# The last step of two layer norms, written on ScalarE instead of VectorE

## The chip, the cores and the metric

The kernel runs on one core of a Trainium2 chip. The core has TensorE (PE, with its weight loads shown as PEld), VectorE (DVE), ScalarE (ACT), GpSimd (POOL) and SyncE (SP), each with its own stream of instructions; they meet at semaphores. The metric is the device time of one execution in microseconds (us). Durations of single instructions are in nanoseconds (ns) where that is said.

## The reference, cut to what matters

The input `x` is 8 batches of 375 frames with 128 features. A context window of five frames gives 371 rows of 256 features in each batch, then attention with 16 heads, then a mixture of 16 experts with a shared one. Both layer norms have no gain and no offset:

```python
def _layernorm(x, axis=-1, eps=1e-05):
    m = jnp.mean(x, axis=axis, keepdims=True)
    v = jnp.var(x, axis=axis, keepdims=True)
    return (x - m) / jnp.sqrt(v + eps)

h = _L0_tok_ref(x, ...)                      # five-frame projection, relu, batch norm
h = h + _L0_attn_ref(_layernorm(h), ...)     # causal attention, 16 heads of 16
h = h + _L0_ffn_ref(_layernorm(h), ...)      # 16 experts, 4 chosen for a row, one shared
```

The value of a layer norm can be had in two ways that differ only in rounding: (x - mean) * r, or x * r + (-mean * r), where r is (v + eps) to the power -0.5.

## The kernel before, in words

The work on attention is a pipeline over the 8 batches. A function `steps` calls `step(s, p, F, M, X, R)` on every engine for s from -2 to 7; four flags say which stages run in a step. F is the front of batch s+2 (projection, first layer norm, queries, keys and values), M finds the maxima of the scores of batch s+1, X computes the exponentials, weighs the values and ends with the second layer norm of batch s, and R chooses experts for batch s-1. The steps with s = -2 and -1 only fill the pipeline and are called the first and second filling step here. The steps with s = 0 to 7 are called the first to the eighth step. The third to the sixth are the two passes of a hardware loop of two steps (`Fori`); the others are written out. Only from the third step on does POOL send rows to the experts (`send`, an indirect DMA of about 1 us of POOL), and F is off in the seventh and eighth steps.

Inside a step each engine runs a loop over the 16 heads h, and a piece of F, M, X or R stands at a fixed head. Nothing is scheduled by a planner on these engines: what is written first is issued first, and an instruction that waits holds all behind it on its engine. A table `WORK` gives the two PSUM banks of `work` in turn to the pieces; a piece may start only when the former user of its bank has been read (`evac`).

A batch has 371 rows, kept as three tiles of 128, 128 and 115 rows (t = 0, 1, 2), each 256 wide.

The first layer norm runs at heads 2 to 8. DVE reads the projection (`conv_evac`, L1012 and L1016), POOL adds the shift of the batch norm (`shift`, L1331) and a bias (`add_bias`, L1339), DVE takes mean and variance (`ln1_stats`, L1022 to L1026), POOL raises the variance to -0.5 (`inverse_deviation`, L1344), DVE writes the normalised tile `n1` (`ln1_norm`, L1031), PE transposes it (`transpose_n1`, L565), ACT copies the transpose (`copy_n1T`, L786). Head 5 on DVE has `ln1_norm(1)` ahead of `normalise(0)` (L1062 and L1064), whose end frees the bank that `transpose_n1(0)` writes.

The second layer norm ends a step. DVE adds the output projection to the residual and takes mean and variance (`residual`, L1072 to L1078), POOL computes the power for three tiles (L1344), DVE writes three normalised tiles into `n2s` (`ln2_norm`, L1083). In the next step, PE transposes them at head 2 (`transpose_n2`, L458).

ACT's stream in a step starts with the DMA of the next frames `xT` (L826), then for each head the exponentials of that head's scores (`exponentials`, L777). PE may write the scores of the next head only once the exponentials of this head have been read from the one bank `ex` (two banks in the eighth step). POOL masks the exponentials of each head with two selects (`mask`, L1322 and L1325), and after four masked heads PE weighs the values (`weigh_values`, L541), and ACT copies the result (`copy_raw`, L781). The step ends on ACT with three copies of values (`values`, L810).

After the eighth step all engines turn to the experts: PE transposes rows (L702), ACT copies them (L875), PE multiplies (L709), ACT applies silu (L884).

## Time and profile before

| | |
|---|---|
| median of 3 runs | 821.74 us (821.2 to 825.09) |
| the profiled execution | 819.21 us, of which its span 817.1 us |
| TensorE busy | 614.4 us, 75% of the span |
| VectorE busy | 508.8 us, 62% |
| ScalarE busy | 277.1 us, 34% |
| GpSimd busy | 406.1 us, 50% |
| granted clock of TensorE, mean | 0.891 of full speed |

The span runs from the first to the last instruction. A busy share says how much of it an engine was at work, and not whether the work was waited for. In a line of a timeline, the first number is when an instruction starts, the second how long it takes, and what stands in square brackets is how long its engine had been idle and what ended that.

### The profile page before, as it was taken

How to read it: one execution, taken by the hardware profiler on the slowest of the kernel's cores; microseconds unless marked ns; L12 is line 12 of the kernel's file. 1: busy time of each engine (PE TensorE's matmuls, PEld its weight loads, DVE VectorE, ACT ScalarE, POOL GpSimd, SP SyncE). 2: the span in 40 equal slices, each digit the busy share in tenths (PEclk: the TensorE clock that was granted, in tenths of full speed). 3: DMA queues.
4: the chain of work that ended last, by engine and by line, in shares of the span. 5: the costliest groups of instructions: out<-in, count | busy, mean ns of one | idle time of the engine just before them, and what ended most of it. 6: DMA issues, size and time to landing. Idle time of an engine off the chain costs nothing.

```text
span 817.1 us, 16399 instructions
## 1 busy us (share of the span) xinstructions
PE 614.4 (75%) x4011; PEld 438.6 (54%) x4012; DVE 508.8 (62%) x1806; ACT 277.1 (34%) x596; POOL 406.1 (50%) x643
## 2 busy tenths in 40 slices
PE   4837599999979979889786769799989989890000
PEld 3424365656546556565454347587777777770000
DVE  3318476796867848778674236367777777782432
ACT  0201245363543524435443424233333333330000
POOL 3303153545838738477473655415555555552221
PEclk9759899999999989999998769999999999995555
DMA  4082745619266392672842743844444444417652
GB/s 143 28 126 26 123 57 82 99 46 156 74 120 128 88 138 75 104 147 74 133 109 105 305 137 112 240 116 144 153 141 140 150 136 147 150 50 225 237 203 79
DMA packets 87267, 103.07 MB, mean 126 GB/s; under 512 B 13987, under 2 KB 77374, under 8 KB 86832
## 3 DMA queue, kind: packets, MB, share of 16 engines
q1 hardware_dynamic: 70576, 72.85, 38.8%
q0 software_dynamic: 11840, 24.98, 9.5%
q10 hardware_dynamic: 4800, 4.65, 2.1%
q8 instruction: 21, 0.34, 0.2%
q14 instruction: 30, 0.25, 0.1%
HBM read 59.30 MB, written 44.73 MB: 127 GB/s over the span
## 4 chain that ended last, share of the span: by engine, by line
PE 50%; issue 14%; DMA 10%; POOL 10%; DVE 8%; SPq 4%; ACT 3%; POOLq 0%; DVEq 0%
PE ex L709 13%; PE pv L721 6%; PE work L557 5%; PE work L702 4%; PE pv L541 4%; DMA Ks<-qk_scratch 3%; PE work L578 3%; POOL expert_rows L1311 3%; SPq L338 2%; DMA qk_scratch<-qkp 2%; DMA yc<-results 2%; POOL total L1415 2%; PE ex L527 2%; ACT P L777 2%; PE mx L716 2%
## 5 line engine op out<-in xcount | busy, mean ns | idle before, releaser
L1400 POOL DMA_INDIRECT results<-scaled,place_i x108 | 106.4, 985 | 110.5 <-issue 58.5
L709 PE MATMUL ex<-w,rowsT 128*128 (+1 forms) x528 | 138.1, 384 | 0.3 <-ACT rowsT L875 0.3
L777 ACT ACTIVATE P<-ex 128x742 f32<-128x742 f32 x120 | 94.7, 789 | 70.5 <-PE ex L529 67.4
L1311 POOL DMA_INDIRECT expert_rows<-n,row_i x96 | 101.6, 1058 | 32.5 <-issue 22.3
L709 PEld LDWEIGHTS ex<-w,rowsT 128*128 128x128 f32 x528 | 90.6, 191 | 9.4 <-issue 0.7
L1004 DVE TENSOR_REDUCE nmax<-mx 128x1 f32<-128x371 f32 x128 | 68.7, 536 | 36.9 <-PE mx L501 33.3
L1322 POOL TENSOR_SCALAR_AFFINE_SELECT P<-P 128x256 f32<-128x256 f32 x128 | 52.8, 413 | 68.7 <-ACT P L777 67.9
L875 ACT ACTIVATE rowsT<-work 128x256 f32<-128x256 f32 x132 | 50.6, 384 | 92.9 <-PE work L702 86.1
L721 PE MATMUL pv<-w,hiddenT 128*128 (+1 forms) x264 | 79.4, 383 | 0.0
L1173 DVE COPY hiddenT<-mx 128x128 f32<-128x128 f32 x132 | 38.5, 291 | 57.6 <-PE mx L716 57.6
L557 PE MATMUL work<-convw,xT 128*128 128x256 f32 (+1 forms) x240 | 62.7, 414 | 6.8 <-DVE u L1012 6.8
L702 PE MATMUL work<-ident,rows 128*128 128x128 f32 x264 | 51.2, 277 | 21.1 <-issue 13.7
L541 PE MATMUL pv<-P,V 128*32 128x371 f32 (+2 forms) x768 | 52.2, 409 | 12.7 <-POOL P L1325 12.4
L884 ACT ACTIVATE silu<-ex 128x128 f32<-128x128 f32 x132 | 36.7, 278 | 66.5 <-PE ex L709 66.5
L500 PE MATMUL mx<-mask_bf,ident_bf 128*128 128x115 bf16 x128 | 29.3, 229 | 38.7 <-DMA Ks<-qk_scratch 20.2
L702 PEld LDWEIGHTS work<-ident,rows 128*128 128x128 f32 x264 | 35.4, 142 | 38.6 <-issue 20.4
L557 PEld LDWEIGHTS work<-convw,xT 128*128 128x128 f32 (+1 forms) x240 | 47.7, 207 | 14.8 <-DVE u L1012 7.2
L1344 POOL TENSOR_TENSOR rstd<-mv,neg_half 128x1 f32<-128x1 f32 (+1 forms) x48 | 28.2, 589 | 55.2 <-DVE mv L1078 53.7
L1007 DVE TENSOR_REDUCE nmax<-mx 128x1 f32<-128x256 f32 x128 | 53.0, 414 | 0.0
L1204 DVE TENSOR_SCALAR scaled<-pv,factor 128x256 f32<-128x256 f32 x108 | 52.2, 483 | 0.4 <-PE pv L721 0.2
L578 PE MATMUL work<-n1T,wqkv 128*128 128x371 f32 x128 | 47.4, 497 | 0.6 <-ACT n1T L786 0.5
L500 PEld LDWEIGHTS mx<-mask_bf,ident_bf 128*128 128x128 bf16 x128 | 13.2, 103 | 62.3 <-DVE nmax L1004 33.7
(189 smaller groups left out, 1297.7 us busy)
## 6 DMA issues: line engine op xcount, KB each, us to landing
rows<-expert_rows SPq DMA_DIRECT2D x132, 134.5 KB, 2.1
qk_scratch<-qkp SPq DMA_DIRECT2D x16, 556.5 KB, 5.1
Qs<-qk_scratch SPq DMA_DIRECT2D x96, 92.8 KB, 3.7
Ks<-qk_scratch SPq DMA_DIRECT2D x96, 92.8 KB, 5.6
yc<-results SPq DMA_DIRECT2D x16, 512.0 KB
w<-w_in SPq DMA_DIRECT2D x3, 2176.0 KB, 14.5
yc<-results SPq DMA_DIRECT2D x8, 460.0 KB
expert_rows<-n SPq DMA_DIRECT2D x24, 134.5 KB
```

Of the source, the lines that this page charges most:

```text
L541: mm = pe.matmul(pv[32 * j:32 * j + VW, g % 2, q0:T], V[p][:, kt, h, :], probs, start=(kt == 0), stop=(kt == NT - 1))
L557: mm = pe.matmul(w[0:ROWS[t], 0:D], xT[:, 128 * t + c:128 * t + c + ROWS[t]], convw[:, c, :], start=(c == 0), stop=(c == CONTEXT - 1))
L578: mm = pe.matmul(w[:, 0:T], wqkv[:, c, qk, 128 * half:128 * (half + 1)], n1T[:, c, 0:T], start=(c == 0), stop=(c == KC - 1))
L702: mm = pe.transpose(work[:, u % 2, 128 * c:128 * (c + 1)], rows[:, u, 128 * c:128 * (c + 1)], ident[:])
L709: mm = pe.matmul(ex[:, u % 2, 0:2 * HID], rowsT[:, u % 2, 128 * c:128 * (c + 1)], w13[:, c, bass.ds(e, 1), :].rearrange("p a h -> p (a h)" ...
L721: pe.matmul(pv[:, u % 2, 0:D], hiddenT[:, u % 2, :], w2[:, bass.ds(e, 1), :].rearrange("p a d -> p (a d)") if e is not None else w2[:, 0, ...
L777: nc.scalar.activation(P[:, h % 8, :, :], scores_bank(h, M)[:, :, 0:T], ACT.Exp).then_inc(exp_done, 1)
L1004: nc.vector.tensor_reduce(nmax[:, 2, h:h + 1], mx[:, 0, 0:T], AX.X, ALU.max, negate=True).then_inc(mxa_done, 1)
L1007: nc.vector.tensor_reduce(nmax[:, 1, h:h + 1], mx[:, 1, 128:384], AX.X, ALU.max, negate=True).then_inc(mxb_done, 1)
L1311: nc.gpsimd.indirect_dma_start(out=expert_rows, out_offset=bass.IndirectOffsetOnAxis(ap=row_i[0:ROWS[t], n:n + 1], axis=0), in_=n2[0:ROWS[ ...
L1322: nc.gpsimd.affine_select(out=blocks, in_=blocks, pattern=[[0, 2], [1, 128]], compare_op=ALU.is_ge, fill=0.0, base=0, channel_multiplier=-1)
L1400: nc.gpsimd.indirect_dma_start(out=results, out_offset=bass.IndirectOffsetOnAxis(ap=place_i[:, u:u + 1], axis=0), in_=scaled[:, u, :], in_ ...
```

## The change

The normalised tiles of both layer norms are written by ACT as `Identity` activations with a scale and a bias for each row, in place of DVE's subtract and multiply. The scale is r as before. The bias is -mean * r; POOL computes it with one more instruction per tile (`shift1`, `shift2`), right behind the power, and waits for the power first. Two semaphores, `norm1_ready` and `norm2_ready`, tell ACT that a tile's bias is there. The 48 instructions of DVE go (24 of each norm), 48 come on ACT and 48 on POOL.

```diff
@@ ScalarE, in step @@
+                def ln1_norm(t):
+                    r, n = ROWS[t], NT * f + t
+                    act.wait_ge(norm1_ready, n + 1)
+                    nc.scalar.activation(n1[0:r, t, :], hcur[0:r, t, :], ACT.Identity, bias=shift1[0:r, t:t + 1],
+                                         scale=rstd[0:r, t:t + 1]).then_inc(n1_ready, 1)
+
+                def ln2_norm(t):
+                    r, n = ROWS[t], NT * s + t
+                    act.wait_ge(norm2_ready, n + 1)
+                    nc.scalar.activation(n2s[p][0:r, t, 0:D], resid[0:r, bass.ds(n, 1), :].rearrange("p a d -> p (a d)"),
+                                         ACT.Identity, bias=shift2[0:r, t:t + 1],
+                                         scale=rstd2[0:r, t:t + 1]).then_inc(n2_ready, 1)
...
                     if R and h == 9:
                         choice_exponentials(s)
+                    if F and 4 <= h < 7:
+                        ln1_norm(h - 4)
                     if F and 6 <= h < 9:
                         copy_n1T(h - 6)
...
                 if F:
                     values(1)
                     values(2)
+                if X:
+                    for t in range(NT):
+                        ln2_norm(t)
@@ VectorE, in step @@
-                def ln1_norm(t):
-                    n = NT * f + t
-                    dve.wait_ge(rstd_ready, n + 1)
-                    nc.vector.tensor_scalar(n1[0:ROWS[t], t, :], hcur[0:ROWS[t], t, :], mv[0:ROWS[t], t, 0:1],
-                                            rstd[0:ROWS[t], t:t + 1], ALU.subtract, ALU.mult).then_inc(n1_ready, 1)
...
-                    if F and 4 <= h < 7:
-                        ln1_norm(h - 4)
                     if X and h == 5:
                         normalise(0)
...
-                if X:
-                    for t in range(NT):
-                        ln2_norm(t)
@@ GpSimd, in step @@
-                def inverse_deviation(t, chain, moments, out, n, ready):
+                def inverse_deviation(t, chain, moments, out, shift, n, ready, both):
+                    r = ROWS[t]
                     pool.wait_ge(chain, 3 * n + 3)
-                    nc.gpsimd.tensor_tensor(out[0:ROWS[t], t:t + 1], moments[0:ROWS[t], t, 1:2], neg_half[0:ROWS[t]],
+                    nc.gpsimd.tensor_tensor(out[0:r, t:t + 1], moments[0:r, t, 1:2], neg_half[0:r],
                                             ALU.pow).then_inc(ready, 1)
+                    wait_apart(pool, ready, n + 1)
+                    nc.gpsimd.tensor_scalar(shift[0:r, t:t + 1], moments[0:r, t, 0:1], out[0:r, t:t + 1], -1.0,
+                                            ALU.mult, ALU.mult).then_inc(both, 1)
```


On ACT, the turn from one step to the next. The rows are those of the turn from the first step to the second, written out of the loop. `V` are the values of the front, `xT` the next frames, `P` the exponentials. Before:

```order
L810 ACTIVATE V<-work 128x16x16 [waits v_mm_ready]
L810 ACTIVATE V<-work 115x16x16 [waits v_mm_ready]
L826 DMA xT<-xT_in 128x375 [waits conv_ready]
L777 ACTIVATE P<-ex 128x742 [waits ex_ready] x3
L761 ACTIVATE n2T<-work 128x371 [waits n2t_ready]
```

Now, where `n_0` is the tile of the second norm, `resid` its input, and `shift` and `rstd` its bias and scale:

```order
L826 ACTIVATE V<-work 128x16x16 [waits v_mm_ready]
L826 ACTIVATE V<-work 115x16x16 [waits v_mm_ready]
L801 ACTIVATE n_0<-resid,shift,rstd 128x256 [waits norm2_ready] x2
L801 ACTIVATE n_0<-resid,shift,rstd 115x256 [waits norm2_ready]
L842 DMA xT<-xT_in 128x375 [waits conv_ready]
L780 ACTIVATE P<-ex 128x742 [waits ex_ready] x3
L764 ACTIVATE n2T<-work 128x371 [waits n2t_ready]
```

The three norms stand between the last values and everything of the next step, so that its DMA of frames and its first exponentials are issued behind a wait for POOL.

On ACT, heads 4 to 8 of the second step. `n1T` is the copy of the transposed tile, `oT_raw` the copy of weighed values. Before:

```order
L777 ACTIVATE P<-ex 128x742 [waits ex_ready]
L781 ACTIVATE oT_raw<-pv 128x371 [waits pv_ready]
L777 ACTIVATE P<-ex 128x742 [waits ex_ready] x2
L786 ACTIVATE n1T<-work 128x2x128 [waits n1t_ready]
L777 ACTIVATE P<-ex 128x742 [waits ex_ready]
L786 ACTIVATE n1T<-work 128x2x128 [waits n1t_ready]
L777 ACTIVATE P<-ex 128x742 [waits pv_ready,ex_ready]
```

Now, where `n` is the tile of the first norm:

```order
L780 ACTIVATE P<-ex 128x742 [waits ex_ready]
L795 ACTIVATE n<-hcur,shift,rstd 128x256 [waits norm1_ready]
L784 ACTIVATE oT_raw<-pv 128x371 [waits pv_ready]
L780 ACTIVATE P<-ex 128x742 [waits ex_ready]
L795 ACTIVATE n<-hcur,shift,rstd 128x256 [waits norm1_ready]
L780 ACTIVATE P<-ex 128x742 [waits ex_ready]
L795 ACTIVATE n<-hcur,shift,rstd 115x256 [waits norm1_ready]
L789 ACTIVATE n1T<-work 128x2x128 [waits n1t_ready]
L780 ACTIVATE P<-ex 128x742 [waits ex_ready]
L789 ACTIVATE n1T<-work 128x2x128 [waits n1t_ready]
```

One norm stands behind the exponentials of each of heads 4, 5 and 6, and each waits for POOL; the copy of weighed values and the exponentials of heads 5, 6 and 7 stand behind them.

On POOL, heads 3 to 5 of the first step. `rstd` is the power, `hcur` the input of the norm, `resid` the residual, `P` the masks. Before:

```order
L1344 TENSOR_TENSOR rstd<-mv,neg_half 128x1 [waits ln_chain]
L1322 AFFINE_SELECT P<-P 128x2x128 [waits exp_done]
L1325 AFFINE_SELECT P<-P 128x128
L1331 TENSOR_TENSOR hcur<-u,bn_shift 115x256 [waits bn_ready]
L1339 TENSOR_TENSOR resid<-hcur,vec 115x256 [waits h_ready]
L1344 TENSOR_TENSOR rstd<-mv,neg_half 128x1 [waits ln_chain]
L1322 AFFINE_SELECT P<-P 128x2x128 [waits exp_done]
L1325 AFFINE_SELECT P<-P 128x128
L1344 TENSOR_TENSOR rstd<-mv,neg_half 115x1 [waits ln_chain]
```

Now, where `shift` is the bias:

```order
L1348 TENSOR_TENSOR rstd<-mv,neg_half 128x1 [waits ln_chain]
L1351 TENSOR_SCALAR shift<-mv,rstd 128x1 [waits rstd_ready]
L1325 AFFINE_SELECT P<-P 128x2x128 [waits exp_done]
L1328 AFFINE_SELECT P<-P 128x128
L1334 TENSOR_TENSOR hcur<-u,bn_shift 115x256 [waits bn_ready]
L1342 TENSOR_TENSOR resid<-hcur,vec 115x256 [waits h_ready]
L1348 TENSOR_TENSOR rstd<-mv,neg_half 128x1 [waits ln_chain]
L1351 TENSOR_SCALAR shift<-mv,rstd 128x1 [waits rstd_ready]
L1325 AFFINE_SELECT P<-P 128x2x128 [waits exp_done]
L1328 AFFINE_SELECT P<-P 128x128
L1348 TENSOR_TENSOR rstd<-mv,neg_half 115x1 [waits ln_chain]
L1351 TENSOR_SCALAR shift<-mv,rstd 115x1 [waits rstd_ready]
```

Behind each power stands one more small instruction with a wait for the power, and the masks of the next head come after it.

## Rows read from the trace of the kernel before

**Rows 1.** The page: busy time, share of the span and instructions of each engine.

```profile
PE 614.4 (75%) x4011; PEld 438.6 (54%) x4012; DVE 508.8 (62%) x1806; ACT 277.1 (34%) x596; POOL 406.1 (50%) x643
```

**Rows 2.** The chain that ended last, third step: start us, us, what.

```profile
209.74 0.58 POOL rstd L1344
...
211.01 0.37 DVE o L1064
```

**Rows 3.** Groups by shape: busy us, mean ns | idle before, releasers.

```profile
L795 ACT ACTIVATE qkp<-work,qkb 128x371 bf16<-128x371 f32 x32 | 18.3, 571 | 30.9 <-PE work L578 30.9
...
L781 ACT ACTIVATE oT_raw<-pv 128x371 f32<-128x371 f32 x32 | 15.3, 477 | 51.0 <-PE pv L541 51.0
...
L1344 POOL TENSOR_TENSOR rstd<-mv,neg_half 128x1 f32<-128x1 f32 x32 | 18.2, 570 | 47.4 <-DVE mv L1078 47.3
```

**Rows 4.** Groups by shape, POOL alone.

```profile
L1277 POOL TENSOR_SCALAR cols<-cols 128x2 f32<-128x2 f32 x1 | 0.2, 239 | 0.9 <-DMA cols<-cols_in 0.9
```

**Rows 5.** Timeline, turn from the third step to the fourth: start us, us.

```profile
243.52 1.26 DVE L1083 TENSOR_SCALAR n<-resid,mv,rstd 128x256 f32 x3
...
243.69 0.65 POOL L1344 TENSOR_TENSOR rstd<-mv,neg_half 115x1 f32<-115x1 f32 x1 [1.02 <-DVE mv L1078]
243.73 0.39 ACT L810 ACTIVATE V<-work 115x256 f32<-115x256 f32 x1 [1.18 <-PE work L585]
...
244.48 0.79 ACT L777 ACTIVATE P<-ex 128x742 f32<-128x742 f32 x1 [0.37 <-PE ex L529]
...
246.03 0.79 ACT L777 ACTIVATE P<-ex 128x742 f32<-128x742 f32 x1 [0.76 <-PE ex L529]
```

**Rows 6.** Timeline, turn from the second step to the third.

```profile
191.73 0.65 POOL L1344 TENSOR_TENSOR rstd<-mv,neg_half 115x1 f32<-115x1 f32 x1 [0.65 <-DVE mv L1078]
...
193.17 0.79 ACT L777 ACTIVATE P<-ex 128x742 f32<-128x742 f32 x1 [0.80 <-PE ex L529]
```

**Rows 7.** Timeline, turn from the fourth step to the fifth.

```profile
298.44 0.54 DVE L1004 TENSOR_REDUCE nmax<-mx 128x1 f32<-128x371 f32 x1 [3.18 <-issue]
...
300.28 0.79 ACT L777 ACTIVATE P<-ex 128x742 f32<-128x742 f32 x1 [4.17 <-PE ex L529]
```

**Rows 8.** Timeline, turn from the sixth step to the seventh.

```profile
399.95 0.65 POOL L1344 TENSOR_TENSOR rstd<-mv,neg_half 115x1 f32<-115x1 f32 x1 [1.02 <-DVE mv L1078]
...
400.55 0.79 ACT L777 ACTIVATE P<-ex 128x742 f32<-128x742 f32 x1 [0.17 <-PE ex L529]
```

**Rows 9.** Timeline, turn from the seventh step to the eighth.

```profile
440.81 0.79 ACT L777 ACTIVATE P<-ex 128x742 f32<-128x742 f32 x1 [2.81 <-PE ex L529]
...
442.54 0.65 POOL L1344 TENSOR_TENSOR rstd<-mv,neg_half 115x1 f32<-115x1 f32 x1 [0.65 <-DVE mv L1078]
...
443.85 0.85 PE L458 MATMUL work<-ident,n 128*128 128x128 f32 x3 [1.70 <-DVE n L1083]
```

**Rows 10.** Timeline, from the last step to the experts.

```profile
487.48 0.66 ACT L875 ACTIVATE rowsT<-work 128x256 f32<-128x256 f32 x2 [5.98 <-PE work L702]
...
487.71 0.65 POOL L1344 TENSOR_TENSOR rstd<-mv,neg_half 115x1 f32<-115x1 f32 x1 [0.39 <-DVE mv L1078]
```

**Rows 11.** Timeline, heads 3 to 8 of the third step.

```profile
204.79 0.74 POOL L1339 TENSOR_TENSOR resid<-hcur,vec 128x256 f32 x1 [0.18 <-POOL hcur L1331]
...
213.12 0.79 ACT L777 ACTIVATE P<-ex 128x742 f32<-128x742 f32 x1 [0.73 <-PE ex L529]
...
215.08 0.30 POOL L1325 TENSOR_SCALAR_AFFINE_SELECT P<-P 128x128 f32<-128x128 f32 x1
...
215.52 1.44 PE L541 MATMUL pv<-P,V 128*32 128x371 f32 x24
```

**Rows 12.** Granted clock of stretches: engines' busy us (x instructions), PEclk, DMA share, GB/s.

```profile
212.00:215.00 3.00, 3.00 (x16) 2.00 (x16) 2.74 (x12) 1.56 (x3) 2.76 (x6) 0.50 0.12 46
```

**Rows 13.** Timeline of DVE alone, fourth step.

```profile
258.08 0.80 DVE L1031 TENSOR_SCALAR n<-hcur,mv,rstd 128x256 f32<-128x256 f32 x1
```

**Rows 14.** The chain in the second filling step.

```profile
68.39 0.32 DVE n L1031
```

13 lines of the change are left out of this document (5 added, 8 removed).

## The prediction

> **What bounds the kernel now.** I read the page first: no engine is full. TensorE is busy 75% of the span, DVE 62%, POOL 50% and ACT 34% [rows 1]. So taking 48 instructions from the busier DVE and giving them to the idle ACT is worth what the waits around them say, not the difference in load. I then read the chain that ended last, one step at a time, and for its stretches the timeline, turn by turn. The reader is to see three kinds of stretch: a stretch in which PE works without a gap; heads 0 to 8 of the third to sixth steps, where POOL is without a gap (masks, sends, adds, powers) and the chain passes through its power, through DVE's normalisation of the outputs and back to PE [rows 2, 11]; and the turns between steps, where PE, ACT and POOL wait for each other in a ring (scores, exponentials, scores).
>
> **Prices.** DVE loses 48 instructions of about 0.41 us (three of them in a row take 1.26 [rows 5]), about 20 us of busy time. ACT gets 48: a copy of 256 elements takes 0.39 us [rows 5], and one pointer operand adds 571 - 477 = 94 ns at 371 elements [rows 3]; the norm has two, so 0.39 + 0.19 = 0.58 us, 28 us in all. POOL gets 48 small instructions. The nearest row is its multiply-type instruction on two elements a partition, 0.24 us [rows 4], with 0.18 us between an instruction and one that waits for it [rows 11]: 0.42 us each. The bounds are 0.24 (no gap) and 0.57 + 0.18 = 0.75 (as dear as the power [rows 3]).
>
> The Trainium skill (ScalarE: Activation LUTs, What ACT_TABLE_LOAD costs) gives 186 ns plus 0.833 ns an element, and about 93 ns for each pointer operand, an estimate of 0.585 us for this norm; the trace's own pair of rows gives the same step. The skill's rules for kernel authors on that page advise VectorE over ScalarE for adds and multiplies, which speaks against this change; the rows only bear it out by 0.17 us an instruction.
>
> **The turns between steps.** Before, the last power of a step ends and DVE writes the third norm, while ACT goes on at once to the next step. After, ACT's stream has the third norm in front of the next frames and the exponentials of head 0. The norm can start at the end of the power plus 0.42 for the bias and 0.05 to get across. From the start of ACT's last instruction of a step to that of the first exponentials it took 244.48 - 243.73 = 0.75 us [rows 5], so the exponentials start 1.22 us after the end of the power at the earliest.
>
> - Third to fourth step: power ends 244.34, exponentials 245.56 for 244.48, +1.1 [rows 5]. Head 1 also waited for DVE's maxima before (1.55 us from head to head, where others take 1.38), so +0.9 to 1.1 goes on. I take 1.0. The fifth to sixth turn looks the same: 1.0.
> - First to second step: its numbers give 0.0, since PE waits for keys there. Second to third: power ends 192.38, exponentials 193.60 for 193.17, +0.4 [rows 6].
> - Fourth to fifth, the loop's branch: DVE starts its maxima after 3.18 us of nothing that the profile shows, and head 1's exponentials wait for that until 300.28 [rows 7]. DVE reaches the branch earlier by three norms, 1.26 less overlap, so -1.2. ACT's own lateness of about 1.1 stays inside that wait.
> - Sixth to seventh: power ends 400.60; no frames are loaded, so about 0.95 after it, 401.55 for 400.55: +1.0 [rows 8].
> - Seventh to eighth: ACT had run three heads ahead before the norms were due, from 440.81; now head 0 waits until about 444.1. PE writes head 2 behind that (about 445.4) and only then transposes the second norm, which was at 443.85 [rows 9]: +1.5.
> - Last step to the experts: POOL's three powers were bunched behind sends, so two biases come ahead of the last power and one behind. The power ends about 488.6, the norm starts about 489.0, and the first copy of rows starts at about 489.5 for 487.48 [rows 10]: +2.0.
>
> Sum of the turns: 0 + 0.4 + 1.0 - 1.2 + 1.0 + 1.0 + 1.5 + 2.0 = 5.7 us. Queued behind each waiting norm on ACT are the frames, the exponentials, so the masks on POOL and PE's next scores.
>
> **Heads 3 to 8.** In the third to sixth steps POOL is without a gap up to the mask of head 7, which ends at 215.38, and PE starts to weigh the values at 215.52 [rows 11]. Three biases come ahead of it: 3 x 0.42 - 0.14 = 1.1 us a step, 4.4 in four. ACT's waits for POOL run beside this: copy, exponentials of head 6 and 7 come up to 1.7 late (head 7 about 214.9 for 213.12, all counted from the start of the step), but the values wait for POOL's mask longer than that. For the same reason an earlier `normalise(0)` on DVE (it stood behind the power of 209.74 to 210.32 and ended at 211.38 [rows 2]; it could be 0.7 earlier) gains nothing. In the first two steps POOL sends nothing; I take 0.2 each, an estimate between 0 and the 1.1 of a loaded step: 0.4.
>
> **Filling steps.** In the second one DVE is the chain, and two norms of 0.32 us stand on it, one of them at 68.39 [rows 14]: -0.6. In the first, the last tile gets a bias, and a norm that is dearer: +0.1.
>
> **TensorE's clock.** In heads 6 to 8 of the third step the granted clock is 0.50, the lower of the levels, 1.2 GHz [rows 12], behind a wait in which PE did nothing. The turns now leave such waits too. I take 0.5 us for each of the three longest, third to fourth, fifth to sixth and sixth to seventh: 1.5. Bounds: nothing, and 1.2 us at each of eight places.
>
> **The sum.** 5.7 + 4.4 + 0.4 - 0.5 + 1.5 = 11.5 us. The profiled span goes from 817.1 to 828.6, its execution from 819.2 to 830.7. The median of the runs shown is 821.7, 2.5 above the profiled one; I add the same sum to it: 833.2. With a bias of 0.24 us the four loaded steps give 2.2 and the turns 1.1 less, and without the clock 11.5 - 2.2 - 1.1 - 1.5 = 6.7: 828.4. With 0.75 us the steps give 4.0 more and the turns 2.3 more, two of the biases at the last turn 0.6 on top: 11.5 + 4.0 + 2.3 + 0.6 = 18.4: 840.
>
> **Rivals.**
> - *Dearer, 840 to 845.* The bias costs as much as the power, or the clock falls at every turn and in the weighing of values. For it: both are POOL instructions with two inputs of one element; against it: the cheap row is of the same kind of instruction. The place is POOL's gapless stretch; it decides from 0.6 us a bias.
> - *Mostly hidden, about 825.* The waits at the turns are taken back later in the step, where PE waits for DVE's maxima at heads 10 and 11, or for keys from memory; the loaded heads keep half. 11.5 becomes about 3. For it: PE does wait at the first two turns for keys. Against it: the chain passes through the exponentials and POOL on most other turns.
> - *Faster, about 816.* DVE is what is late. Price: 1.2 at the loop's branch, 0.6 in the filling step, and at six steps the outputs of head group 0 normalised up to 0.7 earlier, with PE behind it: 4.2 at most. Together -6.0. It decides if POOL's bias costs under 0.1 us or finds gaps; the chain shows POOL's power itself on it [rows 2].
> - *POOL gets faster, 828.4.* One norm on DVE took 0.80 us instead of about 0.41 [rows 13], at a time when POOL was at work, so the two may hold each other up, and on ACT they no longer would. If each of the 12 first norms of the four loaded steps held POOL for 0.40 us, the move gives back 12 x 0.40 = 4.8 us: 833.2 - 4.8 = 828.4. Against it: most of these norms took 0.41 us. The Trainium skill (SBUF — State Buffer, SBUF: two separate sides) says that some instructions of DVE and those of POOL take one pair of ports in turn, each for a whole instruction, and that ACT never waits there; by that rule this case would come about.
> - *It doesn't do what it says:* ACT gets the norms in any case; nothing to weigh.
>
> **How the numbers follow.** Two times within 0.5% (4.1 us, 817.6 to 825.9) can't be told apart here. Forecast 833.2: 0.50. POOL faster: 0.05. Dearer: 0.18. Hidden: 0.20, in the band of no change. Faster: 0.07. So slower 0.73, same 0.20, faster 0.07. The range 822 to 843 leaves out the faster case, a part of the hidden and the end of the dearer one.
>
> **What would show it.** In the profile after: DVE busy about 489 us, ACT about 305, POOL about 418. At the turn from the third step to the fourth, the exponentials start 1.2 us after the end of the last power; at the loop's branch DVE's idle time stays 3.2 us but starts earlier; the first copy of rows comes about 1.5 us after the last power began. POOL's chain shows the bias at about 0.24 us with 0.18 idle ahead of it. The prediction is wrong if the exponentials of head 0 don't wait for the third norm, if POOL shows gaps before the mask of head 7, or if a later wait of PE in the same steps shrinks by what the turn added.

## The result, and the profile after

The changed kernel takes 845.93 us (843.99 to 850.17), where the kernel before took 822.16 us in the same runs: a ratio of 1.029, with a 95% interval of 1.024 to 1.034. It is slower by 24 us. The forecast was 833.2 us, with a range up to 843, so the sign was right and the size wrong by a factor of two.

The page of the changed kernel; its lines are the span, the busy time of each engine, and in tenths over 40 slices the clock granted to TensorE:

```profile
span 842.2 us, 16507 instructions
...
PE 629.5 (75%) x4011; PEld 447.4 (53%) x4012; DVE 493.1 (59%) x1758; ACT 300.8 (36%) x644; POOL 416.9 (50%) x691
...
PEclk9758799999799988998999758799999999995555
```

Against [rows 1], DVE lost 15.7 us, ACT gained 23.7 and POOL 10.8, each a little less than forecast (20, 28 and 12). PE does the same work and is busy 15 us longer: its mean granted clock fell from 0.891 to 0.871. The groups by shape give the prices of what was added (busy us, mean ns, then the idle time ahead):

```profile
L1351 POOL TENSOR_SCALAR shift<-mv,rstd 128x1 f32<-128x1 f32 x32 | 8.9, 278 | 4.9 <-POOL rstd L1348 3.3
...
L795 ACT ACTIVATE n<-hcur,shift,rstd 128x256 f32<-128x256 f32 x16 | 9.6, 600 | 72.4 <-POOL shift L1351 72.4
```

The bias takes 0.28 us and 0.2 us of waiting ahead of it (0.42 was taken for both), the norm 0.60 us (0.58 was taken). So no price was far off. The 72.4 us say that ACT stands idle behind the bias in 16 places.

**Two measures** serve for all kernels below. The 128 exponentials of scores are the beat of the program. The *growth* of a stretch is how much longer it took than in the kernel before: *inside* a step from the exponentials of head 0 to those of head 15, and at a *turn* from there to the next step's head 0 (after the last step to the first copy of rows, L875 and L896). The *lost clock* is 1 minus the granted clock, summed over the stretch: 1.7 us of it is 3.4 us at 1.2 GHz instead of 2.4. Both come from one execution each.

| changed kernel, growth in us | first | second | third | fourth | fifth | sixth | seventh | eighth |
|---|---|---|---|---|---|---|---|---|
| inside the step | 0.3 | -0.2 | 3.0 | 3.6 | 3.0 | 2.8 | -0.1 | -1.5 |
| at the turn behind it | 0.9 | 0.6 | 0.8 | 1.1 | 0.8 | 1.2 | 3.2 | 1.9 |

With 0.5 us before the first step that makes 21.8 us (the tenths are rounded), and 3.3 more come in the experts. Half of the loss, 12.4 us, lies inside the third to sixth steps. Lost clock in these four (each with the turn behind it) is 18.8 us, where it was 10.2 before.

**Inside a loaded step.** The timeline of the third step after (start, duration, engine; in brackets the idle time and what ended it), to be held against [rows 11]:

```profile
212.38 0.26 POOL L1351 TENSOR_SCALAR shift<-mv,rstd 128x1 f32<-128x1 f32 x1 [0.20 <-POOL rstd L1348]
...
212.68 0.60 ACT L795 ACTIVATE n<-hcur,shift,rstd 128x256 f32<-128x256 f32 x1 [2.87 <-POOL shift L1351]
...
214.01 0.49 PE L530 MATMUL ex<-Qs,Ks 99*128 99x371 bf16 x1 [0.50 <-ACT P L780]
...
217.21 0.49 PE L530 MATMUL ex<-Qs,Ks 99*128 99x371 bf16 x1 [1.03 <-ACT P L780]
...
217.80 0.29 POOL L1328 TENSOR_SCALAR_AFFINE_SELECT P<-P 128x128 f32<-128x128 f32 x1
...
218.86 2.66 PE L544 MATMUL pv<-P,V 128*32 128x371 f32 x24
```

PE starts to weigh the values at 218.86, for 215.52 before; this step began 2.1 us late, so 1.3 us were lost up to there, for 1.1 in the forecast. But the path is not the forecast's. POOL's mask of head 7, which was to be what PE waits for last, ends at 218.09, only 0.6 us later in the step than before, and PE starts 0.77 us behind it (0.14 before). PE came to the scores of head 8 late, at 217.21, since they waited for ACT's exponentials of head 7, and these stood behind ACT's third norm, which waited for POOL's bias:

```profile
215.61 0.60 ACT L795 ACTIVATE n<-hcur,shift,rstd 115x256 f32<-115x256 f32 x1 [1.66 <-POOL shift L1351]
...
216.38 0.78 ACT L780 ACTIVATE P<-ex 128x742 f32<-128x742 f32 x1
```

Over the four loaded steps the mask of head 7 ends 0.6, 1.4, 1.5 and 1.3 us later in the step than before, and the weighing starts 1.3, 1.8, 2.1 and 1.7 us later.

In the third step the weighing then takes 2.66 us instead of 1.44, and the exponentials of head 9 come 3.0 us late, counted from the start of the step. The granted clock (the column behind the busy times) tells why:

```profile
212.00:215.00 3.00, 2.03 (x10) 1.06 (x11) 2.06 (x8) 1.27 (x2) 2.57 (x6) 0.61 0.00 0
215.00:218.00 3.00, 1.97 (x11) 1.19 (x9) 1.38 (x6) 1.82 (x4) 2.59 (x7) 0.50 0.13 46
218.00:221.00 3.00, 3.00 (x26) 1.43 (x27) 1.96 (x13) 1.15 (x2) 2.60 (x5) 0.50 0.26 95
221.00:224.00 3.00, 3.00 (x29) 1.83 (x22) 1.41 (x5) 1.75 (x4) 0.70 (x2) 0.69 0.18 47
```

Before, 3 us ran at the lower level [rows 12]; now it is some 10 us, and PE has waits of 0.7, 0.5 and 1.0 us in it.

**A turn.** Third to fourth step, PE, ACT and POOL, against [rows 5]:

```profile
248.40 0.55 POOL L1348 TENSOR_TENSOR rstd<-mv,neg_half 115x1 f32<-115x1 f32 x1 [0.55 <-DVE mv L1093]
...
248.71 1.57 ACT L801 ACTIVATE n<-resid,shift,rstd 128x256 f32 x3
...
249.47 0.22 PE L503 MATMUL mx<-mask_bf,ident_bf 128*128 128x115 bf16 x1 [1.07 <-DMA Ks<-qk_scratch]
...
250.30 0.79 ACT L780 ACTIVATE P<-ex 128x742 f32<-128x742 f32 x1
```

The exponentials start 1.35 us after the end of the last power (248.95), for 1.2 forecast. But PE waits too, for the transfer of the keys `Ks`, which it did not in [rows 5], and its scores are not ready before 250.17. Two things are late at once here; no instruction of the change touches that transfer.

### The profile page after: what moved, and what is told of

It is laid out like the page before. It is cut to its first block, busy times and chain, and to the rows that moved or that the text cites. A ratio compares the mean times of both kernels' runs of the same rounds, so it can differ in the third digit from the quotient of the medians.

```text
span 842.2 us, 16507 instructions
## 1 busy us (share of the span) xinstructions
PE 629.5 (75%) x4011; PEld 447.4 (53%) x4012; DVE 493.1 (59%) x1758; ACT 300.8 (36%) x644; POOL 416.9 (50%) x691
## 4 chain that ended last, share of the span: by engine, by line
PE 49%; issue 12%; POOL 12%; DVE 9%; DMA 8%; ACT 4%; SPq 3%; POOLq 0%; DVEq 0%; ACTq 0%
PE ex L712 14%; PE pv L724 7%; PE pv L544 4%; PE work L705 4%; PE work L581 3%; PE work L560 3%; POOL expert_rows L1314 3%; DMA Ks<-qk_scratch 2%; DMA yc<-results 2%; ACT P L780 2%; POOL P L1325 2%; PE mx L719 2%; SPq L341 2%; POOL total L1422 2%; PE ex L530 2%
## 5 line engine op out<-in xcount | busy, mean ns | idle before, releaser
L712 PE MATMUL ex<-w,rowsT 128*128 (+1 forms) x528 | 140.2, 389 | 1.9 <-ACT rowsT L896 1.9
L896 ACT ACTIVATE rowsT<-work 128x256 f32<-128x256 f32 x132 | 50.5, 384 | 86.9 <-PE work L705 81.6
L705 PE MATMUL work<-ident,rows 128*128 128x128 f32 x264 | 51.8, 279 | 19.7 <-issue 13.3
L544 PE MATMUL pv<-P,V 128*32 128x371 f32 (+2 forms) x768 | 55.9, 432 | 11.6 <-POOL P L1328 11.5
L530 PE MATMUL ex<-Qs,Ks 99*128 99x371 bf16 x120 | 42.2, 351 | 19.6 <-ACT P L780 19.0
L1027 DVE TENSOR_REDUCE nmax<-mx 128x1 f32<-128x128 f32 x128 | 36.6, 286 | 26.4 <-PE mx L513 24.3
```

Source lines behind the costliest of these rows:

```text
L530: pe.matmul(ex[:, 0, 0:T], k[:, h, 0:128], q[:, h, 0:T], start=True, stop=True)
L544: mm = pe.matmul(pv[32 * j:32 * j + VW, g % 2, q0:T], V[p][:, kt, h, :], probs, start=(kt == 0), stop=(kt == NT - 1))
L705: mm = pe.transpose(work[:, u % 2, 128 * c:128 * (c + 1)], rows[:, u, 128 * c:128 * (c + 1)], ident[:])
L712: mm = pe.matmul(ex[:, u % 2, 0:2 * HID], rowsT[:, u % 2, 128 * c:128 * (c + 1)], w13[:, c, bass.ds(e, 1), :].rearrange("p a h -> p (a h)" ...
```

## The experiments

Each run was timed beside the kernel before. The ratio is to that, with its 95% interval. "Inside" is the growth inside the third to sixth steps, with the lost clock of these steps in parentheses (10.2 in the kernel before); "turns" is the sum of the growth at the seven turns other than seventh to eighth, which has its own column. "Moved" says whether the kernel declares the two new tiles, which comes up in the last group.

| kernel | ratio | inside (lost clock) | turns | 7th to 8th | moved |
|---|---|---|---|---|---|
| the change | 1.029 (1.024 to 1.034) | 12.4 (18.8) | 7.2 | 3.2 | yes |
| second norm only | 1.020 (1.017 to 1.023) | 2.7 (11.9) | 8.2 | 6.5 | yes |
| first norm only | 1.019 (1.015 to 1.023) | 13.0 (18.4) | 3.2 | 3.5 | yes |
| bias only, unread | 1.021 (1.018 to 1.024) | 11.7 (18.8) | 3.8 | 3.2 | yes |
| change + fillers at heads 6 to 8 | 1.025 (1.020 to 1.029) | 3.9 (5.1) | 7.5 | 6.4 | yes |
| change, no bias | 1.012 (1.008 to 1.017) | 0.2 (6.8) | 6.5 | 5.9 | yes |
| change, bias on DVE | 1.019 (1.014 to 1.024) | 0.4 (6.5) | 8.8 | 6.4 | yes |
| before, adds late | 0.989 (0.986 to 0.992) | -6.6 (3.4) | -0.3 | 0.0 | no |
| change, adds late | 1.018 (1.012 to 1.024) | 0.6 (8.5) | 8.7 | 6.5 | yes |
| change, norms later on ACT | 1.028 (1.023 to 1.034) | 14.5 (18.8) | 3.5 | 0.0 | yes |
| before, second norms later | 1.003 (1.000 to 1.005) | -1.5 (8.5) | 0.1 | 3.3 | no |
| before, adds and norms later | 1.000 (0.997 to 1.003) | -4.5 (3.4) | -0.2 | 3.2 | no |
| change, adds and norms later | 1.016 (1.011 to 1.021) | 2.6 (8.5) | 3.9 | 3.7 | yes |
| before + fillers | 1.005 (1.002 to 1.007) | -4.9 (3.4) | 6.7 | 1.2 | no |
| change + same fillers | 1.030 (1.025 to 1.036) | 3.3 (8.5) | 13.6 | 3.2 | yes |
| before, adds late + fillers | 1.000 (0.997 to 1.003) | -7.7 (3.4) | 6.5 | 0.0 | no |
| before, adds late, bias unread | 1.009 (1.006 to 1.013) | 1.3 (8.5) | 6.3 | 3.3 | yes |
| before, tiles only | 1.009 (1.005 to 1.012) | 0.8 (6.8) | 3.1 | 3.7 | yes |
| change, tiles in old places | 1.030 (1.025 to 1.034) | 12.0 (18.8) | 7.3 | 6.3 | no |

### Which part: one norm, the other, or POOL alone

The first theory was that two parts add up: the first norm costs inside the steps and the second at the turns, both through ACT's queue.

Second norm only: `ln1_norm` goes back to DVE, and its bias away.

```diff
-inverse_deviation(h - 3, ln_chain, mv, rstd, shift1, NT * f + h - 3, rstd_ready, norm1_ready)
+inverse_deviation(h - 3, ln_chain, mv, rstd, shift1, NT * f + h - 3, rstd_ready, None)   # None: power only
```

> Only the second layer norm's scaling moves to ScalarE with a POOL bias; the first stays a DVE instruction and its POOL code is that of before. Theory (the loss has two parts: the loaded heads 3 to 8, where the first norm sits, cost about 3 us a step and 13 us in all, and the turns with the run into the experts cost about 8 us): about 830 us, 7 to 10 us over before, with heads 3 to 8 of the third step within 0.5 us of before. Rival A (the turns start the half-clock stretches, so that the loaded heads pay for the second norm): 838 or more, and the third step's heads 3 to 8 still lose 2 us or more. Rival B (the second norm is hidden and only the first costs): within 2 us of before.

First norm only: the same for `ln2_norm`.

```diff
-inverse_deviation(t, ln2_chain, mv2, rstd2, shift2, NT * s + t, rstd2_ready, norm2_ready)
+inverse_deviation(t, ln2_chain, mv2, rstd2, shift2, NT * s + t, rstd2_ready, None)
```

> Only the first layer norm's scaling moves to ScalarE with a POOL bias; the second stays on DVE. Theory (two parts that add up): about 836 us, 13 to 16 us over before, the exponentials of the third step 3 us late by head 9 as in the changed kernel and the turns as before. Rival A (the two parts are not additive, each needs the other's delay): under 830 us. Rival B (all of the loss belongs to the second norm): within 2 us of before.

Bias only: POOL as in the change, the norms on DVE as before.

```diff
+wait_apart(pool, ready, n + 1)
+nc.gpsimd.tensor_scalar(shift[0:r, t:t + 1], moments[0:r, t, 0:1], out[0:r, t:t + 1], -1.0,
+                        ALU.mult, ALU.mult).then_inc(both, 1)
```

> Both norms stay on DVE as before, and POOL makes the six biases a step all the same; nothing reads them, so the kernel's output is that of before. It prices POOL's six extra instructions (0.28 us and a gap of 0.2 us each) without any queue of ScalarE behind them. Theory (the loss comes from ScalarE's queue being held, not from POOL's own work): 823 to 827 us, 1 to 5 us over before, since the powers of the second and third row tile come 0.45 and 0.9 us later for the turn, and the masks a little later. Rival (POOL's work delays masks, sends and powers, and that is the loss): 832 us or more.

Measured: 837.2, 838.5 and 838.8 us. The places came out about as expected: the first norm carries nearly all of the growth inside the loaded steps (13.0 against 2.7), and the turns grow more with the second. The sizes did not. The second norm alone was to give about 830, with heads 3 to 8 of the third step within 0.5 us of before; that step grew by 2.2 us, which is rival A's sign. The first norm alone was to leave the turns as they were, and they grew by 3.2 us and, into the eighth step, 3.5. And the third run felled the theory: POOL's instructions alone, with nothing behind them, cost 17 us, where 1 to 5 were expected, and inside the loaded steps they cost 11.7 us, where the change costs 12.4. So nearly as much is lost there with no norm in ACT's queue.

### Whether the clock carries it

Fillers: products whose result nobody reads, where PE would wait in the loaded heads.

```diff
+def filler(t):
+    w = bank("n1t", t)
+    for _ in range(4):
+        pe.matmul(w[:, 256:512], ident_bf[:], mask_bf[:, :, :].rearrange("p a c -> p (a c)"), start=True, stop=True, ...)
...
+if F and X and h in (7, 8): filler(h - 6)     # ahead of exp_scores(h)
+if F and X and h == 6: filler(0)              # ahead of transpose_n1(0)
```

> The changed kernel with 12 more TensorE products a step in the six steps that have both an entering batch and exponentials: four 128x256 bf16 products (about 0.11 us each at the full clock) into unused columns of the bank of the n1 transpose, ahead of the transpose of head 6 and ahead of the score products of heads 7 and 8, where TensorE otherwise waits. They add work and remove only TensorE's idle stretches. Theory (the loaded heads lose most of their 3 us a step because the waits there let TensorE's clock fall to half for 9 us instead of 3): the granted clock at heads 6 to 9 of the third step goes back towards 1, and the kernel comes 4 to 8 us under the changed kernel, 838 to 842 us. Rival (the time goes into the waits themselves, and the low clock only accompanies them): the same 846 us or up to 6 us more, since the extra products are then added to TensorE's work.

Measured: 841.4 us, 4.5 under the change, just inside the theory's 4 to 8. Two stretches of the third step, to be held against those of the change above:

```profile
212.00:215.00 3.00, 2.20 (x21) 1.50 (x19) 2.56 (x10) 1.27 (x2) 2.61 (x6) 1.00 0.00 0
215.00:218.00 3.00, 1.67 (x15) 1.01 (x14) 1.30 (x6) 1.80 (x4) 2.58 (x6) 1.00 0.12 46
```

The clock stays at the upper level through waits of PE (0.7 and 1.3 us in this step), and the growth inside the four steps falls from 12.4 to 3.9 us although PE has 48 more products. In all four, PE now starts to weigh the values within 0.1 us of the end of POOL's mask of head 7: with the clock up, the mask is what it waits for last. So by this run 3.9 us are the waits, near the 4.4 of the forecast, and 8.5 us came with the low clock that followed them. The whole kernel got only half of this: the turn into the eighth step went from 3.2 to 6.4.

### Whether POOL is the bound in the loaded heads

The new theory: POOL has no idle time in heads 3 to 9 of the loaded steps, so what is added there moves the masks, and the rest follows.

No bias: ACT waits for the deviation alone and takes the mean as bias, and POOL's instruction goes (its lines are not shown), so that the kernel leaves out -mean * r.

```diff
-act.wait_ge(norm1_ready, n + 1)
-nc.scalar.activation(n1[...], hcur[...], ACT.Identity, bias=shift1[0:r, t:t + 1], scale=...)
+act.wait_ge(rstd_ready, n + 1)
+nc.scalar.activation(n1[...], hcur[...], ACT.Identity, bias=mv[0:r, t, 0:1], scale=...)
```

> The changed kernel without POOL's bias instructions: ScalarE scales both norms, waits for the deviation alone, and takes the mean itself as bias, so the bias is left out of the computation. New theory P, after the run in which POOL's bias instructions alone cost 17 us: POOL runs without idle time through heads 3 to 9 of the loaded steps, so each microsecond added there moves the masks, the values product and with it TensorE's clock, and the move of the six scalings to ScalarE costs little: 822 to 828 us. Rival Q (ScalarE's queue, held by the norms ahead of the exponentials, is an equal cause by itself): 832 us or more.

Bias on DVE: `shift_bias(h - 4, ...)` on DVE at heads 4 to 6 and at the end of the step, and none on POOL.

```diff
+dve.wait_ge(ready, n + 1)
+nc.vector.tensor_scalar(shift[0:r, t:t + 1], moments[0:r, t, 0:1], out[0:r, t:t + 1], -1.0, ALU.mult, ALU.mult)
```

> The changed kernel with the bias made by VectorE (one instruction of 128x1 elements behind the statistics of the next row tile) in place of POOL; ScalarE scales as in the change. Theory P (POOL's time in the loaded heads is the loss): 823 to 830 us, since VectorE gives up 0.4 us a row tile and takes back 0.1. Rival Q (ScalarE's queue is the loss): 832 us or more, and no better than the run without bias instructions by more than 1 us.

Adds late, in the kernel before and in the changed one; POOL waits once more for its own additions of the step before:

```diff
+if M:
+    wait_apart(pool, resid_ready, n - NT + 1)
 nc.gpsimd.tensor_tensor(hcur[0:r, t, :], u2[0:r, t % 2, :], bn_shift[0:r], ALU.add).then_inc(h_ready, 1)
-if M:
-    add_bias(t)
...
+if F and M and 13 <= h:
+    add_bias(h - 13)
```

> The kernel before, where POOL's three additions of the output bias to the residual rows (0.73 us each and a wait of 0.18 ahead of each) stand at heads 13 to 15 instead of heads 2 to 4, where POOL has no idle time; nothing is added or removed but a wait of POOL on its own additions of the step before. Theory P (POOL bounds heads 3 to 9): 2.7 us a step out of a full POOL in four loaded steps, and its follow-on in the clock with it: 805 to 815 us, 6 to 16 us under before. Rival Q (POOL is busy but not the bound there; its added instructions hurt by another way, such as the turns): within 2 us of before.

> The changed kernel with the same move of POOL's additions to heads 13 to 15. Theory P: POOL's heads 3 to 9 are then 1.2 us a step shorter than in the kernel before in spite of the bias instructions, so nearly all of the loss goes: 815 to 828 us. Rival Q: 838 us or more, the loss of the change stays whole or nearly so.

Measured: 832.3, 836.6, 812.3 and 834.4 us. Inside the loaded steps all four go the theory's way: without bias on POOL the growth is 0.2 and 0.4 us; with 2.7 us of POOL moved out of heads 2 to 4, it is -6.6; with bias and late adds together, 0.6. The kernels of the table with 11.7 us or more are those that have the first norm's bias in a full POOL, and no fillers. But 0.6 is 7.2 us more than the kernel before has with the same late adds, so the change costs something there even where POOL has been given room. The kernel before with late adds is 9 us faster than before, and the only one that is clearly under it. Its third step at heads 4 to 9:

```profile
206.00:209.00 3.00, 2.62 (x24) 1.66 (x28) 3.00 (x14) 2.21 (x5) 2.61 (x7) 1.00 0.26 95
209.00:212.00 3.00, 3.00 (x42) 1.93 (x35) 2.86 (x18) 1.91 (x5) 2.76 (x5) 1.00 0.12 46
212.00:215.00 3.00, 3.00 (x20) 1.91 (x19) 2.91 (x9) 1.87 (x4) 2.58 (x6) 1.00 0.27 66
```

For the whole kernels the theory fell short: 822 to 828 was expected without the bias, and it was 832.3; 823 to 830 with the bias on DVE, and it was 836.6; 815 to 828 for the change with late adds, and it was 834.4. The first two are the 832 or more of the rival, by which ACT's queue is a cause by itself. What stays is at the turns: 6.5 to 8.8 us in the table wherever ACT has the second norms, and another 5.9 to 6.5 before the eighth step.

### What the turns cost

Norms later on ACT:

```diff
-if F and 4 <= h < 7:  ln1_norm(h - 4)
+if F and 5 <= h < 8:  ln1_norm(h - 5)
...
 exponentials(h)
+if R and h == 0:
+    for t in range(NT): ln2_norm(s, p, t)     # of the step before; was the end of that step
```

> The changed kernel with its norms later in ScalarE's stream: the first norm's row tile t behind the exponentials of head 5+t instead of 4+t, and all three of the second norm behind the first exponentials of the next step (for the last step behind the first Silu of the experts) instead of ahead of them. POOL's work is as in the change. Theory T (two causes: POOL's bias in the full heads 3 to 9, and at the turns the next step's first exponentials, queued on ScalarE behind norms that wait for POOL): only the second goes, so heads 3 to 9 of the third to sixth steps still lose about 12 us, and the turns win 0.5 to 1 us each, the one into the eighth step 3 us: 833 to 840 us. Rival (POOL is the one cause, at the turns too): 843 to 848 us, no gain over the change.

The kernel before, with DVE's second norms moved in the same way behind `maxima(0)`; then this with late adds; then the changed kernel with late adds and later norms. Their edits are those shown.

> The kernel before with VectorE's three second norms behind the three row maxima of head 0 of the next step, instead of ahead of them (for the last step behind the first product of the experts). Theory T (a turn ends with VectorE's maxima and TensorE's scores, which wait for norms that nobody needs for two heads yet): 0.5 to 1.2 us a turn in seven turns, 813 to 819 us. Rival (the turn ends with the transfer of the stacks Ks, or the norms only trade places with other work of VectorE): within 2 us of before.

> The kernel before with both moves: POOL's three additions to the residual rows at heads 13 to 15, and VectorE's second norms behind the maxima of head 0. Theory T: the two gains add up, since one lies in heads 3 to 9 and the other at the turns: 803 to 811 us. Rival (the turn's gain is not there): 811 to 814 us, as with the first move alone.

> The changed kernel with POOL's additions at heads 13 to 15 and its norms later in ScalarE's stream. Theory T (both causes of the loss answered, the change itself then worth its time on VectorE): 812 to 823 us, 11 to 22 us under the same kernel with the late additions alone (834). Rival (what is left is the price of POOL's bias, wherever ScalarE's norms stand): 830 us or more.

Measured: 843.6, 823.8, 820.6 and 834.5 us. In the first, the turns behave as the theory says: 7.2 falls to 3.5 and the 3.2 before the eighth step to 0. So the exponentials of head 0 did stand behind the norms. But the gain is given back, and the whole time is the rival's: the growth inside the loaded steps goes to 14.5, most of it in the third and sixth step (5.3 and 5.6), where PE now waits 1.1 and 1.0 us for a later n1, and the second step grows by 2.4. The other three missed their ranges too (813 to 819, 803 to 811, 812 to 823). In the kernel before, moving DVE's norms wins nothing at the turns (0.1): they were not what a turn ends with. Together with late adds they take the gain of those away. Against late adds alone (medians 8.3 us apart, these two traces 13.3) the trace puts 2.1 us inside the loaded steps, 2.1 in the second step, 3.2 before the eighth, 1.3 in it and 4.7 in the experts.

The column "7th to 8th" can be read across all kernels, with the time that the 12 output products of that turn take. The changed kernel, and the one without bias:

```profile
455.81 2.83 PE L613 MATMUL work<-wo,oT 128*128 128x256 f32 x12
...
461.67 0.60 ACT L801 ACTIVATE n<-resid,shift,rstd 115x256 f32<-115x256 f32 x1 [0.59 <-POOL shift L1351]
462.17 0.77 ACT L780 ACTIVATE P<-ex 128x742 f32<-128x742 f32 x1
```

```profile
443.27 3.85 PE L613 MATMUL work<-wo,oT 128*128 128x256 f32 x12 [0.24 <-ACT oT L838]
...
449.70 0.60 ACT L801 ACTIVATE n<-resid,mv,rstd 115x256 f32<-115x256 f32 x1 [0.59 <-POOL rstd L1348]
450.21 0.77 ACT L780 ACTIVATE P<-ex 128x742 f32<-128x742 f32 x1
```

| | products 2.83 us (upper clock) | products 3.8 to 5.0 us (lower) |
|---|---|---|
| second norms not ahead of the exponentials | 0, 0, 0, 0, 1.2 us (5 kernels, before among them) | 3.2 to 3.7 us (7 kernels) |
| second norms on ACT ahead of them | 3.2, 3.2 us (2 kernels) | 5.9 to 6.5 us (6 kernels) |

Two separate costs of about 3.2 us: the norms in ACT's queue, and a low stretch of the clock which falls on this turn or not. All of them but one fit. In which kernels the stretch falls there does not hang on the change: it hits the kernel before too, if DVE's norms are moved.

### The clock again, with a control

Fillers as before, and six more products of 128x128 each ahead of `weigh_values(3)`, `transpose_raw(3)` and `transpose_o(0)`, in both kernels and in the one with late adds; and late adds with the unread bias.

```diff
+def turn_filler(w):
+    for _ in range(6): pe.matmul(w, ident_bf[:], mask_bf[:, 0, :], start=True, stop=True, ...)
...
+if M: turn_filler(pv[:, 1, 384:512])
 weigh_values(3)
+if M: turn_filler(bank("onorm", 3)[:, 384:512])
 transpose_raw(3)
```

> The kernel before with fillers on TensorE: the 12 products of 128x256 bf16 a step at heads 6 to 8 as in the filler run on the changed kernel, and 18 of 128x128 at the end of each step but the last, six each ahead of the last values product, of the transpose behind it and of the transposes of o, into unused columns of banks that TensorE owns then. Control. Theory C (most of the change's loss is clock that its waits lose): before has few low stretches in the steps, so the fillers win little here: 812 to 823 us. Rival (fillers win the same in any kernel, and the gain in the changed kernel said nothing of its loss): 817 or less together with the changed kernel's distance to it staying at 20 us or more.

> The changed kernel with exactly the fillers of f1_before_fill. Theory C: the distance to f1_before_fill shrinks to 8 to 14 us (what the waits cost with the clock up), so 825 to 834 us, and the piece of 3.2 us before the eighth step is gone from its trace with the half clock there. Rival (the waits themselves are the loss, the clock only goes with them): distance 18 us or more, 836 us or more.

> The kernel before with POOL's additions at heads 13 to 15 and the same fillers. Theory C: that kernel has no low stretch in four of its first six steps, so the fillers have only the loop branch, the seventh step and the first filling to win from: 806 to 813 us, within 6 us under the same kernel without them. Rival (the fillers only add work where the clock is up): 813 to 818 us.

> The kernel before with POOL's additions at heads 13 to 15 and POOL's six bias instructions a step, which nothing reads; both norms on VectorE. Theory P (the bias costs because POOL has no idle time in heads 3 to 9; 2.7 us a step are free there now and 1.5 are taken back): 812 to 818 us, so at most 6 us over the kernel with the late additions alone, where the same six instructions cost 17 us without that room. Rival (the instructions cost wherever POOL stands, through the turns): 824 us or more.

Measured: 825.2, 845.6, 821.8 and 828.5 us. The control speaks against a clock theory of the whole loss: the distance between the two kernels with fillers is 20.4 us, hardly less than 24. Inside the loaded steps it is 8.2 us (3.3 less -4.9) for 12.4 without them, so a third of it went, not the two thirds of the run before. This is a bound from one side, since the fillers did not hold the clock up in both kernels: the changed one still lost 8.5 us of clock there, the other 3.4. All three kernels with fillers came in above the theory's ranges. The fillers at the turns made a new cost of 5.5 to 6.1 us at the loop's branch in all three kernels, partly given back inside the fifth step, and so are a poor tool for the whole time. This is PE there in the kernel before with fillers:

```profile
298.60 0.28 PE L500 MATMUL mx<-mask_bf,ident_bf 128*128 128x115 bf16 x1 [3.04 <-issue]
```

The last of the four missed as well: with room on POOL, the unread bias was to cost 6 us at most, and it costs 16; 828.5 us is the rival's range. By the traces, which lie 25 us apart here, 7.9 us are inside the loaded steps (1.3 for -6.6), 6.6 at the turns, 3.3 before the eighth step. So inside the steps, too, room on POOL did not make the bias cheap. An instruction that nobody reads can't hold up a turn by its result, so something else came with it.

### What came with it: the places of the tiles

In the traces of the kernels that declare `shift1` and `shift2`, PE waits for the keys at turns where it did not before, with or without a bias: 3.8 to 7.7 us in all up to the seventh step, where the kernels without these tiles have 0.4 to 2.0. The tiles are small, but all tiles declared behind the first move by 32 bytes in SBUF, and all behind the second by 64, `Qs` and `Ks` among them.

Tiles only, on the kernel before:

```diff
 rstd = sb("rstd", [128, NT])
+shift1 = sb("shift1", [128, NT])
...
 rstd2 = sb("rstd2", [128, NT])
+shift2 = sb("shift2", [128, NT])
```

> The kernel before with the change's two tiles of 128x3 (shift1 behind rstd, shift2 behind rstd2) declared and never used: every tile from resid to rstd2 lies 32 bytes further in SBUF, all behind them 64 bytes further, and no instruction differs but in addresses. Theory A (the addresses carry a part of the loss, seen in transfers that land later): 828 to 836 us, 7 to 15 us over before, the transfer of Ks 9.3 to 9.7 us from its issue to TensorE's first product that waits for it, in place of 8.3 to 8.8. Theory B (POOL's and ScalarE's instructions are the loss, and the addresses mean nothing): within 2 us of before.

The change with the tiles inside the room of old ones:

```diff
-rstd = sb("rstd", [128, NT])
-shift1 = sb("shift1", [128, NT])
+rstd = sb("rstd", [128, 2 * NT])
+shift1 = rstd[:, NT:2 * NT]
```

> The changed kernel with its shift values kept in three more columns of the tiles rstd and rstd2, whose places have room for them, so that every other tile lies where it lies in the kernel before; the same instructions as in the change. Theory A: the loss shrinks by what g1_tiles_only costs, to 829 to 838 us. Theory B: 843 to 848 us, as the change.

Measured: 828.7 us, 0.9% over before (0.5 to 1.2%), from a change in which no instruction differs but by addresses; and 847.1 us, no gain over the change. The first lies in theory A's range, the second in theory B's. The transfers answer to the places in both. Issue and median time to landing of `Ks`, tiles only first, then the change with its tiles in old places:

```profile
Ks<-qk_scratch SPq DMA_DIRECT2D x96, 92.8 KB, 6.1
```

```profile
Ks<-qk_scratch SPq DMA_DIRECT2D x96, 92.8 KB, 5.6
```

In the 7 kernels whose tiles did not move it is 5.4 to 5.7 us, in the 13 others 5.9 to 6.4, without overlap. At the turn from the second to the third step the transfer was issued at 185.73 and 186.08, and PE got to its maxima like this:

```profile
195.01 0.22 PE L502 MATMUL mx<-mask_bf,ident_bf 128*128 128x115 bf16 x1 [1.26 <-DMA Ks<-qk_scratch]
```

```profile
194.68 0.22 PE L503 MATMUL mx<-mask_bf,ident_bf 128*128 128x115 bf16 x1 [0.61 <-DMA Ks<-qk_scratch]
```

That is 9.28 and 8.60 us. So the late keys are the addresses' doing, as theory A had it. That they carry a part of the change's loss did not show in the whole time. The turn from the third to the fourth step with the tiles in old places says why; PE's first row has no wait for the keys now, and its scores are there at 249.76:

```profile
249.06 0.21 PE L503 MATMUL mx<-mask_bf,ident_bf 128*128 128x115 bf16 x1
```

```profile
250.04 1.08 ACT L801 ACTIVATE n<-resid,rstd 128x256 f32 x2
...
251.15 0.79 ACT L780 ACTIVATE P<-ex 128x742 f32<-128x742 f32 x1
```

The exponentials still come at 251.15, behind the norms. The seven turns cost 7.2 us with the tiles moved and 7.3 without: the late keys and ACT's norms lie beside each other, and removing one leaves the other.

At one place the old addresses do win: behind the loop's branch, where the exponentials of head 1 wait for DVE's first maxima. The changed kernel first, then the one with its tiles in old places:

```profile
308.20 0.54 DVE L1025 TENSOR_REDUCE nmax<-mx 128x1 f32<-128x371 f32 x1 [4.70 <-issue]
```

```profile
307.78 0.54 DVE L1025 TENSOR_REDUCE nmax<-mx 128x1 f32<-128x371 f32 x1 [3.28 <-issue]
```

Counted from the last exponentials of the fourth step, head 1 of the fifth comes 0.3 us later than before in the first, and 1.6 us earlier in the second. Up to the end of the seventh step the kernel with old places is 1.8 us better, counted from the first exponentials; then its next turn has the low clock that this turn of the change has not (6.3 for 3.2), and the gain is gone.

## Why the prediction was right and wrong

*Prices.* Near: 0.60 for 0.58 us a norm, 0.48 for 0.42 us a bias. The Trainium skill (ScalarE: Activation LUTs, What ACT_TABLE_LOAD costs) gave an estimate of 0.585; the trace agrees within 3%.

*Heads 3 to 8 of the loaded steps, 4.4 us.* That three biases on a full POOL cost time there was right: without them the growth is 0.2 and 0.4 us, and alone, with the tiles moved, they make 11.7. The delay of POOL's mask of head 7 is 4.8 us in the four steps, near the forecast. The growth was 12.4 us. The failed step is the term for the clock: "0.5 us for each of the three longest" turns, 1.5 us, was put at the turns, while the low stretch lay in the very heads in which POOL's delay and ACT's waiting norms leave PE idle, and the page of before already had one there [rows 12]. With the filler run as measure, 3.9 of the 12.4 are waits and 8.5 clock; with the pair of filler kernels it is 8.2 and 4.2. Which of the two is nearer stays open. A second step failed with it: ACT's queue was to run beside POOL, since "the values wait for POOL's mask longer than that". In the changed kernel PE started to weigh the values 0.8 us behind the mask in all four steps, held by scores that had waited for ACT's exponentials behind the third norm and that ran at the lower clock, and the start came 6.9 us later in all, for 4.4. Only with the clock up, in the filler run, was the mask last again. And POOL was without a gap in three of the four steps of the kernel before; the fifth has one of 1.56 us.

*The turns, 5.7 us.* Measured 10.4 up to the exponentials of head 0. Two terms of the forecast hold for a later place, at head 1 behind the loop's branch and behind PE's third scores in the eighth step; read there, the turns cost 8.1. Six were right within 0.2 us each: second to third (0.6), third to fourth (0.8), fifth to sixth (0.8), sixth to seventh (1.2), into the experts (1.9), and seventh to eighth, where head 0 was to come 3.3 us late and 1.5 to go on: it came 3.2 late, and the eighth step won back 1.5, which leaves 1.7. Two missed. First to second: 0.9 for 0.0; the late keys alone give 1.0 there, and the norms without them 0.5. The loop's branch: the forecast said -1.2 for head 1, with DVE idle for 3.2 us as before but earlier. The changed kernel has +0.3 there and 4.70 us of idle time. With the tiles in their old places it is -1.6 us and 3.28 of idle time. So by this pair of traces the step of the argument was right for the instructions, and the addresses took it away.

*Filling steps, -0.5, and the first two steps, 0.4.* The first two steps grew by 0.1 us inside. The filling steps: measured +0.5 up to the first exponentials; but the start alone differs by up to 6 us between executions of different kernels, so one profile says nothing on it. The hidden case's claim that the turns are taken back later in the step was not borne out in the third to sixth steps, none of which shrank.

*Experts.* Left out of the sum, and 3.3 us. From the first copy of rows to 560 us the lost clock is 6.8 us, for 1.7 before. What lowered it there was not tried.

*Rivals.* The dearer case (840 to 845) came nearest to the 845.93 us: its price of the bias was wrong, its "the clock falls in the weighing of values" was right. POOL faster, 4.8 us: the run without the bias would have shown it, as steps that shrink by 1.2 us each; they shrank by 0.3 to 0.7 in three and grew by 1.6 in the fourth. The trace bears out little of it: POOL's busy time grew by 13.6 us with the biases and DVE's norms (bias only), and by 10.8 with the biases and ACT's norms. The Trainium skill (SBUF — State Buffer, SBUF: two separate sides) has some instructions of DVE and those of POOL take one pair of ports in turn; the 2.8 us between these two runs agree with it in sign, and no step was shorter for it.

*What was not thought of.* That a declaration moves the other tiles. Alone it costs 7 us (1.009), with later keys and, in its trace, a low clock before the eighth step. Inside the change it costs 2 us at the loop's branch by the traces, and nothing that the median could show.

**Where the 24 us are**, by the runs: about 12 inside the loaded steps from POOL's biases and the clock that follows; about 7 at seven turns from the norms ahead of ACT's exponentials, beside which the late keys hide; 3 before the eighth step from the same queue; 3 in the experts with a lower clock, whose cause stays open; and 1.6 given back inside the last two steps. These are growths of one execution, and parts of it are not additive: the first norm alone and the second alone cost 16 us each, and 24 together.

## What to carry to other kernels

Before an instruction is given to an engine "with room", look at the stretch where it will stand: POOL was 50% busy over the span and had no gap where the biases went, and moving its additions out of that stretch won 1.1% with nothing removed. Then ask what PE does in the new wait, since the clock lost behind it cost between half of the wait and twice the wait here. And when a change declares a tile, run the kernel before with the declaration alone, or put the tile where it moves no other.
